# One PSUM bank for the attention product of both heads, a third bank for the key scores, and the normalization of a unit directly behind its last product

## The chip, the cores and the metric

The kernel runs as one program on the 8 cores of one Trainium2 chip. Every core computes 2 of the 16 sequences and talks to no other core. The metric is the time of one execution in device microseconds, taken on the slowest core. Engine names as the profile has them: PE is TensorE (PEld its weight loads), DVE is VectorE, ACT is ScalarE, POOL is GpSimd, SP is the queue that issues the DMAs.

## The reference

One transformer layer: attention with a compressed key/value, then a feed-forward layer with quantized activations and weights.

```
B, T, E = (2, 2048, 1024);  H, DH, DKV, DR = 16, 64, 256, 32
q_c = shape_heads(x @ Wq, DH);  q_r = _rope(shape_heads(x @ Wqr, DR))
latent = x @ Wkvd
k_c = shape_heads(latent @ Wku, DH);  v = shape_heads(latent @ Wvu, DH)
k_r = _rope(x @ Wkr), the same for all heads
scores = einsum('bhqd,bhkd->bhqk', [q_c, q_r], [k_c, k_r]) / sqrt(DH + DR), causal
m = max(scores);  exp_scores = exp(scores - m)
attn = exp_scores / (sum(exp_scores) + exp(lobo_log))
y = einsum('bhqk,bhkd->bhqd', attn, v);  x = x + (y over heads) @ Wo
x = x + ffn(layernorm(x)), hidden 1024, inner 4096, with rounded activations and weights
```

The input of the attention is layernorm(x) too. What the change touches is the row maximum, the exponentials, the product with v and the division.

## The kernel before

The program has a prologue and an attention stage for the first sequence, the same two for the second, and one feed-forward stage over all 32 tiles of 128 rows. Only the attention stages (`stage_attention`) are touched.

An attention stage goes through 8 pairs of heads (p, or P over both sequences), and each pair through 8 units: 4 blocks Q of 512 query rows times the 2 heads hd of the pair. A unit (Q, hd) is worked on twice:

- Row scores. Query rows on the partitions, keys along the free axis, only to find each row's maximum. Items (Q, hd, t, c): 4 row tiles t, and Q + 1 blocks c of 512 keys. PE writes S in PSUM bank n % 2 (`row_scores`, L789, with the mask matmul L795 on the diagonal), DVE reduces it (`maximum`, L896). A last small reduce (L901) ends the unit; POOL splits the maximum (`split`), PE transposes it (`transposed_maxima`, L854), ACT copies it into rows 96 to 127 of the query operand (L1005).
- Key scores. Keys on the partitions, 512 queries along the free axis, with the negated maximum now inside the operand. Items (Q, hd, j): 4Q + 4 key tiles j. PE writes bank 2 + n % 2 (`key_scores`, L805, mask L811), ACT takes the exponential into one of 12 slots of PT (`exponential`, L990), and PE multiplies PT with v, up to four 128x65 products an item (`product`, L841; column 65 gives the row sum). The products of a whole unit accumulate in one bank, 6 + hd, so the two heads use the banks in turn. Then DVE normalizes (`normalize`: den L915, reciprocal L921, the multiplication oS L925), and SP stores oS.

Beside these run the projections of the next pair's queries and keys (`project`, L208 into bank 5 and L215 into bank 4; DVE `q_times_table` L223; POOL `q_evict`; ACT `k_evict` L243), and work on the side: in the first sequence ACT sums the absolute values of the weights (L1025, 96 pieces) and DVE normalizes the input of the second (L935 to L953), in the second sequence POOL and ACT quantize the weights (L1096, L1032).

The order is written out by hand. Both streams have 80 items a pair, 640 a stage. Every engine runs one loop over steps x = 0 to 673, and at step x does what its table says: PE does row scores item x, key scores item x - 26 (LE), project item x - 18 (LX), the product of item x - 31 (LP), and, 6 steps (LT) behind the last row-score item of a unit, the transposes. DVE does maximum x, then what belongs to the input's statistics, then `q_times_table` for a projection that ended at x - 19, and last `normalize` for a unit whose last product was item x - 32, so one step behind that product. ACT does exponential x - 26, the copy L1005, `k_evict`, and the pieces on the side. Each engine works strictly in this order, so one wait holds all that is behind it. The waits that tie the engines together are these:

```
need(tensor, m_max, n - 1)       # row_scores(n): DVE is through with item n - 2
need(tensor, e_exp, n - 1)       # key_scores(n): ACT is through with item n - 2
tensor.wait_ge(e_exp, n + 1)     # product(n)
need(tensor, o_sb, 8 * (NPAIR * s + p) + 2 * Q + hd - 1)   # product, j == 0
vector.wait_ge(p_done, n + 1)    # normalize
```

The last products of the 8 units of a pair lie at positions 3, 7, 15, 23, 35, 47, 63 and 79 of the pair's 80 items, so there are 64 such ends a stage and 128 in all.

Of the kernel before, what the change touches and what calls it, by code (L numbers as in the profile page):

```python
# [26 lines left out]
NPAIR = H // 2  # L27
# [27 lines left out]
def build_program():  # L55
# [39 lines left out]
    def sem(name):  # L95
        return ctx.enter_context(nc.semaphore(name))
# [4 lines left out]
    def need(eng, s, n):  # L101
        if n > 0:
            eng.wait_ge(s, n)
# [492 lines left out]

    m_ps, m_max = sem("m_ps"), sem("m_max")
# [56 lines left out]
    def stage_attention(s):  # L654
# [36 lines left out]
        with nc.Block() as blk:  # L691
# [89 lines left out]
            def _(tensor):  # L781
# [18 lines left out]
                def key_scores(n, P, Q, hd, j):  # L800
                    off = max(0, 128 * (j - 4 * Q))
                    if j == 0:
                        tensor.wait_ge(m_row, 8 * P + 2 * Q + hd + 1)
                    need(tensor, e_exp, n - 1)
                    mm = tensor.matmul(  # L805
                        out=bank(2 + n % 2, 512, off),
                        lhsT=KT[P % 2][hd][:, 128 * j:128 * j + 128],
                        rhs=QT[P % 2][hd][:, 512 * Q + off:512 * (Q + 1)],
                        start=True, stop=(j < 4 * Q))
                    if j >= 4 * Q:  # L810
                        mm = tensor.matmul(  # L811
                            out=bank(2 + n % 2, off + 128, off),
                            lhsT=c_mask[:], rhs=c_ident[:], start=False,
                            stop=True)
                    mm.then_inc(e_ps, 1)
# [19 lines left out]
                def product(n, p, Q, hd, j):  # L835
                    tensor.wait_ge(e_exp, n + 1)
                    if j == 0:
                        need(tensor, o_sb,
                             8 * (NPAIR * s + p) + 2 * Q + hd - 1)
                    for t in range(max(0, j - 4 * Q), 4):  # L840
                        mm = tensor.matmul(  # L841
                            out=S[:, 512 * (6 + hd) + 65 * t:
                                  512 * (6 + hd) + 65 * t + 65],
# [17 lines left out]
                for x in range(NSTEP):  # L861
# [13 lines left out]
                    at = stream(x, LP)  # L875
                    if at:
                        product(NMAIN * s + x - LP, at[0], *e_items[at[1]])
# [8 lines left out]
            def _(vector):  # L886
# [20 lines left out]
                def normalize(n, p, Q, hd):  # L907
# [3 lines left out]
                    o3 = S[:, 512 * (6 + hd):512 * (6 + hd) + 260].rearrange(  # L911
# [53 lines left out]
                for x in range(NSTEP):  # L965
# [12 lines left out]
                    at = stream(x, LP + 1)  # L978
                    if at and at[1] in e_end:
                        normalize(NMAIN * s + x - LP - 1, at[0],  # L980
                                  *e_end[at[1]])

            @blk.scalar
            def _(scalar):
                def exponential(n, p, Q, hd, j):
                    off = max(0, 128 * (j - 4 * Q))
                    if n - NPT >= NMAIN * s:
# [4 lines left out]
                        in_=bank(2 + n % 2, 512, off),  # L992
# [447 lines left out]
```

## Time and profile before

| | us |
|---|---|
| three timed executions | 3051.35, 3180.38, 2879.03 (median 3051.35) |
| the profiled execution | 2876.73 |
| its span, slowest core (core 2) | 2875.2 |
| spans of the eight cores | 2862.4 to 2875.2 |
| prologue of the first sequence | about 0 to 108 |
| attention of the first sequence | about 108 to 728 |
| prologue of the second | about 728 to 793 |
| attention of the second | about 793 to 1392 |
| feed-forward stage | about 1392 to 2875 |

The views read are these: the page's busy shares; the windows view, which sums each engine's busy time in a stretch; the view of waits, which says which engine stood idle in front of which instruction and whose completion ended that; the groups of instructions by line with busy time, count and mean duration; and the timeline. A name such as "S L805 <- ACT PT L990" reads: the matmul at line 805 that writes S waited for ACT's line 990, which writes PT. An engine's rows overlap a little, since a row lasts until its writes are acknowledged: the distance from start to start is what an instruction costs its engine.

### The profile page before, as it was taken

The page shows a single profiled execution, that of the slowest core. Times are in us where ns is not written, and L with a number is a line of the kernel's source. Part 1 is how long each engine was busy: PE and PEld are TensorE (multiplying, and loading weights), DVE is VectorE, ACT ScalarE, POOL GpSimd, SP SyncE. Part 2 cuts the span into 40 slices and gives each one's busy share as a digit, 9 for nine tenths or more (in the row PEclk, how much of TensorE's full clock was granted, in tenths as well). Part 3 has the DMA queues.
Part 4 walks back from the last instruction along what each step waited for, and adds up shares of the span by engine and source line. Part 5 has one row for each costly group of instructions (what it writes and reads, how often), then busy time and mean ns, then how long its engine had stood idle before and what let it go on. Part 6 is the DMA issues. An engine that isn't in the chain of part 4 may idle for free.

```text
span 2875.2 us, 56585 instructions; the slowest of 8 cores (2862.4 to 2875.2 us)
## 1 busy us (share of the span) xinstructions
PE 2589.5 (90%) x16578; PEld 1302.0 (45%) x16578; DVE 1816.4 (63%) x3292; ACT 1277.5 (44%) x2154; POOL 591.6 (21%) x1044
## 2 busy tenths in 40 slices
PE   3888888888888888888599999999999999999997
PEld 1354454455445555554244444444444444444443
DVE  5787888787277877877265555555555555555552
ACT  2588888888468888888311111111121111211110
POOL 4433333332245555553000000000000000000000
PEclk9899999999989999999799999999999999999999
DMA  9455464548044444446522222322223322232221
GB/s 245 111 149 146 114 162 127 151 112 172 10 136 132 133 131 129 131 119 190 168 56 63 52 59 52 70 63 52 60 51 70 62 52 60 51 71 62 52 50 50
DMA packets 395810, 282.22 MB, mean 98 GB/s; under 512 B 312064, under 2 KB 353152, under 8 KB 394624
## 3 DMA queue, kind: packets, MB, share of 16 engines
q1 hardware_dynamic: 395520, 278.60, 38.8%
q8 instruction: 151, 2.47, 0.4%
q14 instruction: 139, 1.14, 0.1%
HBM read 175.78 MB, written 44.04 MB: 76 GB/s over the span
## 4 chain that ended last, share of the span: by engine, by line
PE 50%; DMA 1%; DVE 0%; issue 0%; ACT 0%; DVEq 0%; SPq 0%; ACTq 0%
PE psD L1246 15%; PE psG L1228 15%; PE psU L1228 15%; PE psO L1205 4%; DMA gqT<-gupq 0%; DMA xqT<-xq 0%; DMA aT<-a_scr 0%; DVE h L1313 0%; DVE xq L1324 0%; DVE fst L1283 0%; DVE osb L1374 0%; ACT L1257 0%; DVE x L1279 0%; DVE gup L1334 0%; DVE mx L1337 0%
## 5 line engine op out<-in xcount | busy, mean ns | idle before, releaser
L896 DVE TENSOR_REDUCE nmx<-S 128x1 f32<-128x512 f32 (+3 forms) x1280 | 751.4, 607 | 183.8 <-PE S L789 103.3
L990 ACT ACTIVATE PT<-S 128x512 bf16<-128x512 f32 (+3 forms) x1280 | 655.8, 531 | 196.1 <-PE S L805 90.1
L1269 ACT ACTIVATE gates<-psG,fg 128x1024 f32<-128x1024 f32 x128 | 142.6, 1114 | 1038.0 <-PE psG L1228 1037.6
L789 PE MATMUL S<-KT,QT 96*128 96x512 bf16 (+3 forms) x1280 | 453.7, 356 | 78.3 <-DVE nmx L896 63.7
L805 PE MATMUL S<-QT,KT 128*128 128x512 bf16 (+3 forms) x1280 | 446.4, 349 | 83.5 <-ACT PT L990 78.1
L1228 PE MATMUL psG<-w8g,xqT 128*128 128x512 fp8e4 x2048 | 465.8, 381 | 15.0 <-DMA xqT<-xq 15.0
L1228 PE MATMUL psU<-w8u,xqT 128*128 128x512 fp8e4 x2048 | 462.9, 379 | 0.0
L1246 PE MATMUL psD<-w8d,gqT 128*128 128x512 fp8e4 x2048 | 448.6, 380 | 12.8 <-DMA gqT<-gupq 12.8
L1334 DVE TENSOR_TENSOR gup<-psU,gates 128x1024 f32<-128x1024 f32 x128 | 156.7, 1225 | 429.6 <-PE psU L1228 429.6
L208 PE MATMUL S<-w8g,w8u 128*128 128x512 bf16 x1024 | 374.1, 381 | 6.1 <-DVE qtmp L223 5.9
L841 PEld LDWEIGHTS S<-V,PT 128*128 128x128 bf16 x4352 | 284.9, 97 | 191.2 <-issue 5.8
L841 PE MATMUL S<-V,PT 128*128 128x65 bf16 x4352 | 339.9, 194 | 0.1
L1228 PEld LDWEIGHTS psG<-w8g,xqT 128*128 128x128 bf16 x2048 | 200.9, 98 | 259.4 <-issue 19.9
L1246 PEld LDWEIGHTS psD<-w8d,gqT 128*128 128x128 bf16 x2048 | 200.6, 98 | 255.7 <-issue 15.1
L1228 PEld LDWEIGHTS psU<-w8u,xqT 128*128 128x128 bf16 x2048 | 200.4, 98 | 241.6
L805 PEld LDWEIGHTS S<-QT,KT 128*128 128x128 bf16 x1280 | 124.7, 97 | 178.8 <-issue 139.0
L789 PEld LDWEIGHTS S<-KT,QT 96*128 96x128 bf16 x1280 | 124.9, 98 | 131.8 <-issue 115.0
L238 POOL TENSOR_TENSOR QT<-qtmp,qswp 32x512 bf16<-32x512 f32 x128 | 161.3, 1260 | 18.9 <-POOL QT L236 6.5
L1337 DVE TENSOR_REDUCE mx<-gup 128x1 f32<-128x1024 f32 x128 | 156.2, 1220 | 13.6 <-DVE gup L1334 0.5
L233 POOL COPY qswp<-qtmp 32x512 f32<-32x512 f32 x128 | 78.0, 609 | 390.9 <-DVE qtmp L223 385.5
L1374 DVE SCALAR_TENSOR_TENSOR osb<-psD,fd,x 128x1024 f32<-128x1024 f32 x32 | 41.1, 1284 | 147.3 <-PE psD L1246 147.3
L208 PEld LDWEIGHTS S<-w8g,w8u 128*128 128x128 bf16 x1024 | 99.1, 97 | 75.8 <-issue 25.9
(101 smaller groups left out, 2408.2 us busy)
## 6 DMA issues: line engine op xcount, KB each, us to landing
wr<-wgT SPq DMA_DIRECT2D x64, 512.0 KB, 5.9
wr<-wuT SPq DMA_DIRECT2D x64, 512.0 KB, 4.6
wr<-wdT SPq DMA_DIRECT2D x64, 512.0 KB, 4.8
w8u<-wqp SPq DMA_DIRECT2D x16, 1024.0 KB, 8.8
fx<-x SPq DMA_DIRECT2D x32, 512.0 KB, 5.2
out<-osb SPq DMA_DIRECT2D x32, 512.0 KB, 5.6
w_scr<-w8o SPq DMA_DIRECT2D x96, 128.0 KB, 1.7
xb<-x SPq DMA_DIRECT2D x16, 512.0 KB, 6.0
```

The costliest lines, as they stand in the source:

```text
L208: return tensor.matmul(out=ps, lhsT=wqb[P % 2][:, a:a + 128], rhs=hT[:, T * k + 512 * c:T * k + 512 * (c + 1)], start=(k == 0), stop=(k == 7))
L238: gpsimd.tensor_tensor(q[64:96, cols], tq[64:96, :], qswp[64:96, :], ALU.add).then_inc(q_ev, 1)
L789: mm = tensor.matmul(out=bank(n % 2, w), lhsT=QT[P % 2][hd][0:96, 128 * i:128 * i + 128], rhs=KT[P % 2][hd][0:96, 512 * c:512 * c + w], st ...
L805: mm = tensor.matmul(out=bank(2 + n % 2, 512, off), lhsT=KT[P % 2][hd][:, 128 * j:128 * j + 128], rhs=QT[P % 2][hd][:, 512 * Q + off:512 * ...
L841: mm = tensor.matmul(out=S[:, 512 * (6 + hd) + 65 * t: 512 * (6 + hd) + 65 * t + 65], lhsT=pt(p, Q, hd, j, 128 * t, 128 * t + 128), rhs=V3 ...
L896: vector.tensor_reduce(out=nmx[U % 2][:, a:a + 1], in_=bank(n % 2, w), axis=AX.X, op=ALU.max, negate=True).then_inc(m_max, 1)
L990: scalar.activation(out=pt(p, Q, hd, j, off), in_=bank(2 + n % 2, 512, off), func=AF.Exp).then_inc(e_exp, 1)
L1228: mm = tensor.matmul(out=ps[:, 512 * n:512 * (n + 1)], lhsT=xqT[t % 2][:, 128 * k: 128 * k + 128], rhs=wsb[:, a:a + 512], start=(k == 0), ...
L1246: mm = tensor.matmul(out=psD[:, 512 * n:512 * (n + 1)], lhsT=gqT[:, 128 * k:128 * k + 128], rhs=w8d[:, a:a + 512], start=(k == 0), stop=(k ...
L1269: scalar.activation(out=gates[u % 2][:], in_=psG[:], func=AF.Silu, scale=fg[:, t:t + 1]).then_inc(f_gate, 1)
L1334: vector.tensor_tensor(gup[:, q4], psU[:], gates[u % 2][:], ALU.mult).then_inc(f_gup, 1)
L1337: vown.count(vector.tensor_reduce(out=mx[:, Q:Q + 1], in_=gup[:, q4], axis=AX.X, op=ALU.max, apply_absolute_value=True))
```

## The change

- All products go to bank 6, for both heads. The first product of a unit now waits for the normalization of the unit just before it, not of the one before that.
- Bank 7 becomes the third bank of the key scores: item n writes bank 2, 3 or 7 by n % 3, and waits for the exponential of item n - 3, not n - 2.
- The product stream leaves out the steps of a unit's items j = 0 and j = 1, does items 0 and 1 together at the step of j = 2, and items 2 and 3 together at the step of j = 3; from j = 4 on it is as before (`products_at`). The step of a unit's last product stays.
- DVE normalizes a unit at the step of its last product (x - LP), not one step later.

```
+    def products_at(n):
+
+        if not 0 <= n < NMAIN:
+            return ()
+        j = e_items[n % 80][2]
+        return {0: (), 1: (), 2: (n - 2, n - 1), 3: (n - 1, n)}.get(j, (n,))
@@ key_scores
-                    need(tensor, e_exp, n - 1)
+                    need(tensor, e_exp, n - 2)
                     mm = tensor.matmul(
-                        out=bank(2 + n % 2, 512, off),
+                        out=bank((2, 3, 7)[n % 3], 512, off),
@@ product
                     if j == 0:
                         need(tensor, o_sb,
-                             8 * (NPAIR * s + p) + 2 * Q + hd - 1)
+                             8 * (NPAIR * s + p) + 2 * Q + hd)
...
-                            out=S[:, 512 * (6 + hd) + 65 * t:
-                                  512 * (6 + hd) + 65 * t + 65],
+                            out=S[:, 3072 + 65 * t:3072 + 65 * t + 65],
@@ the loop of tensor
-                    at = stream(x, LP)
-                    if at:
-                        product(NMAIN * s + x - LP, at[0], *e_items[at[1]])
+                    for n in products_at(x - LP):
+                        p, i = divmod(n, 80)
+                        product(NMAIN * s + n, p, *e_items[i])
@@ the loop of vector
-                    at = stream(x, LP + 1)
+                    at = stream(x, LP)
                     if at and at[1] in e_end:
-                        normalize(NMAIN * s + x - LP - 1, at[0],
+                        normalize(NMAIN * s + x - LP, at[0],
                                   *e_end[at[1]])
@@ exponential
-                        in_=bank(2 + n % 2, 512, off),
+                        in_=bank((2, 3, 7)[n % 3], 512, off),
```

How the rows stand on PE, around steps 66 to 69 of the fourth pair of the first sequence, where a unit of block Q = 2 ends with item 35 and the next begins. L789 is the row score, L795 its mask, L805 the key score, L208 a projection, L841 the products. Before:

```order
L789 MATMUL S<-KT,QT 128x512 [waits m_max]
L805 MATMUL S<-QT,KT 128x512 [waits e_exp]
L208 MATMUL S<-w8g,w8u 128x512
L841 MATMUL S<-V,PT 128x65 [waits e_exp]
L789 MATMUL S<-KT,QT 128x128 [waits m_max]
L795 MATMUL S<-sb_c_mask,sb_c_ident 128x128
L805 MATMUL S<-QT,KT 128x512 [waits e_exp]
L208 MATMUL S<-w8g,w8u 128x512
L841 MATMUL S<-V,PT 128x65 [waits e_exp,o_sb]
L841 MATMUL S<-V,PT 128x65 x3
```

And now, with L796, L802, L812 and L848 as the same four lines, from the row-score item behind the last product to the first products of the new unit:

```order
L796 MATMUL S<-KT,QT 128x128 [waits m_max]
L802 MATMUL S<-sb_c_mask,sb_c_ident 128x128
L812 MATMUL S<-QT,KT 128x512 [waits e_exp]
L208 MATMUL S<-w8g,w8u 128x512
L796 MATMUL S<-KT,QT 128x512 [waits m_max]
L812 MATMUL S<-QT,KT 128x512 [waits e_exp]
L796 MATMUL S<-KT,QT 128x512 [waits m_max]
L812 MATMUL S<-QT,KT 128x512 [waits e_exp]
L848 MATMUL S<-V,PT 128x65 [waits e_exp,o_sb]
L848 MATMUL S<-V,PT 128x65 x3
L848 MATMUL S<-V,PT 128x65 [waits e_exp]
L848 MATMUL S<-V,PT 128x65 x3
```

Two steps have no products between row score and row score, and the first product stands behind the third row score of the new unit, with the second one directly behind it.

On DVE at the same place (L896 the maximum, L915, L921 and L925 the normalization, L223 the projection's multiplication). Before:

```order
L896 TENSOR_REDUCE nmx_1<-S 128x1 [waits m_negmax,m_split,m_ps]
L896 TENSOR_REDUCE nmx_1<-S 128x1 [waits m_ps] x3
L915 TENSOR_SCALAR den_0<-S,c 128x4 [waits p_done,o_sb]
L921 RECIPROCAL den_0<-den_0 128x4 [waits o_den]
L925 TENSOR_TENSOR oS_0<-S,den_0 128x256 [waits o_rec,o_out0]
L896 TENSOR_REDUCE nmx_1<-S 128x1 [waits m_ps]
L223 TENSOR_TENSOR qtmp<-S,w8u 128x512 [waits q_ps,q_evicted]
```

Now (L902, L921, L927 and L931 are the same lines):

```order
L902 TENSOR_REDUCE nmx_1<-S 128x1 [waits m_negmax,m_split,m_ps]
L902 TENSOR_REDUCE nmx_1<-S 128x1 [waits m_ps] x2
L921 TENSOR_SCALAR den_0<-S,c 128x4 [waits p_done,o_sb]
L927 RECIPROCAL den_0<-den_0 128x4 [waits o_den]
L931 TENSOR_TENSOR oS_0<-S,den_0 128x256 [waits o_rec,o_out0]
L902 TENSOR_REDUCE nmx_1<-S 128x1 [waits m_ps] x2
L223 TENSOR_TENSOR qtmp<-S,w8u 128x512 [waits q_ps,q_evicted]
```

The normalization has moved ahead of one maximum. At two of the eight ends of a pair (positions 7 and 47 of the items, steps 38 and 78) this puts it behind `q_times_table` with no maximum between. Before, on DVE around step 38:

```order
L223 TENSOR_TENSOR qtmp<-S,w8u 128x512 [waits q_ps,q_evicted]
L896 TENSOR_REDUCE nmx_1<-S 128x1 [waits m_ps]
L915 TENSOR_SCALAR den_1<-S,c 128x4 [waits p_done,o_sb]
L921 RECIPROCAL den_1<-den_1 128x4 [waits o_den]
L925 TENSOR_TENSOR oS_1<-S,den_1 128x256 [waits o_rec,o_out1]
```

Now:

```order
L223 TENSOR_TENSOR qtmp<-S,w8u 128x512 [waits q_ps,q_evicted]
L921 TENSOR_SCALAR den_1<-S,c 128x4 [waits p_done,o_sb]
L927 RECIPROCAL den_1<-den_1 128x4 [waits o_den]
L931 TENSOR_TENSOR oS_1<-S,den_1 128x256 [waits o_rec,o_out1]
L902 TENSOR_REDUCE nmx_1<-S 128x1 [waits m_ps] x8
```

The maximum that stood ahead of L915 is now one of the eight behind the normalization. No instruction of work is added or taken away on any engine, and the orders of ACT, POOL and SP stay as they were.

## Rows read from the trace of the kernel before

**Rows 1.** The page, part 1: busy us, share of the span, instructions.
```profile
PE 2589.5 (90%) x16578; PEld 1302.0 (45%) x16578; DVE 1816.4 (63%) x3292; ACT 1277.5 (44%) x2154; POOL 591.6 (21%) x1044
```
**Rows 2.** Windows view, first attention stage: length, busy us of PE, PEld, DVE, ACT, POOL.
```profile
125.00:400.00 275.00, 234.09 (x2110) 136.02 (x2109) 226.28 (x474) 222.16 (x430) 104.22 (x207) 0.98 0.53 139
```
**Rows 3.** Waits of the whole span: us in total, times, longest us.
```profile
PE S L805 <- ACT PT L990: 78.1, 132, 3.0
...
PE S L789 <- DVE nmx L896: 63.7, 117, 1.7
...
PE S L854 <- ACT KT L243: 15.9, 26, 0.7
```
**Rows 4.** Waits of PE in the first attention stage, window 125:730.
```profile
PE S L805 <- ACT PT L990: 43.3, 60, 3.0
```
**Rows 5.** Waits of PE in the second attention stage, window 790:1392.
```profile
PE S L805 <- ACT PT L990: 34.8, 72, 1.6
```
**Rows 6.** Timeline of PE: start, length, instruction, [idle before it].
```profile
386.67 0.38 PE L789 MATMUL S<-KT,QT 96*128 96x512 bf16 x1
386.89 0.38 PE L805 MATMUL S<-QT,KT 128*128 128x512 bf16 x1
387.11 0.38 PE L208 MATMUL S<-w8g,w8u 128*128 128x512 bf16 x1
387.32 0.28 PE L841 MATMUL S<-V,PT 128*128 128x65 bf16 x4
387.45 0.38 PE L789 MATMUL S<-KT,QT 96*128 96x512 bf16 x1
389.11 0.38 PE L805 MATMUL S<-QT,KT 128*128 128x512 bf16 x1 [1.28 <-ACT PT L990]
```
**Rows 7.** Timeline of ACT over the same stretch.
```profile
386.59 0.58 ACT L1005 CAST QT<-S 32x512 bf16<-32x512 f32 x1
387.19 1.06 ACT L1025 ACTIVATE wr<-wr 128x1024 f32<-128x1024 f32 x1
388.15 0.19 ACT L1025 ACTIVATION_READ_ACCUMULATOR wr<-wr 128x1 f32 x1
388.36 1.81 ACT L990 ACTIVATE PT<-S 128x512 bf16<-128x512 f32 x3
```
**Rows 8.** Timeline of PE: first and last of 28 waits for ACT over 0.77 us.
```profile
155.43 0.38 PE L805 MATMUL S<-QT,KT 128*128 128x512 bf16 x1 [1.28 <-ACT PT L990]
...
1375.59 0.32 PE L805 MATMUL S<-QT,KT 128*128 128x384 bf16 x1 [0.97 <-ACT PT L990]
```
**Rows 9.** Timeline of PE in the last steps of the second attention stage, no row scores left.
```profile
1384.84 0.38 PE L805 MATMUL S<-QT,KT 128*128 128x512 bf16 x1 [0.23 <-ACT PT L990]
```
**Rows 10.** Timeline of DVE around a normalization.
```profile
362.90 1.41 DVE L896 TENSOR_REDUCE nmx<-S 128x1 f32<-128x512 f32 x2
364.22 0.21 DVE L915 TENSOR_SCALAR den<-S,c 128x4 f32<-128x4 f32 x1
364.54 0.18 DVE L921 RECIPROCAL den<-den 128x4 f32<-128x4 f32 x1
364.89 0.42 DVE L925 TENSOR_TENSOR oS<-S,den 128x256 bf16<-128x256 f32 x1 [0.17 <-DVE den L921]
365.23 0.55 DVE L896 TENSOR_REDUCE nmx<-S 128x1 f32<-128x384 f32 x1
```
**Rows 11.** Timeline of PE behind that normalization: two row scores.
```profile
364.60 0.38 PE L789 MATMUL S<-KT,QT 96*128 96x512 bf16 x1
...
365.93 0.38 PE L789 MATMUL S<-KT,QT 96*128 96x512 bf16 x1 [0.56 <-DVE nmx L896]
```
**Rows 12.** Groups by line and form: count, busy us, mean ns, idle before.
```profile
L896 DVE TENSOR_REDUCE nmx<-S 128x1 f32<-128x512 f32 x896 | 605.8, 688 | 141.7 <-PE S L789 103.3 <-PE S L795 20.3 <-DVE nmv L941 1.7
...
L223 DVE TENSOR_TENSOR qtmp<-S,w8u 128x512 f32<-128x512 f32 x128 | 87.0, 682 | 20.1 <-PE S L208 20.0
```

More of the change, by code:

```diff
@@ L811, in key_scores @@
                         mm = tensor.matmul(
-                            out=bank(2 + n % 2, off + 128, off),
+                            out=bank((2, 3, 7)[n % 3], off + 128, off),
                             lhsT=c_mask[:], rhs=c_ident[:], start=False,
@@ L910, in normalize @@
                     h = 2 * p + hd
-                    o3 = S[:, 512 * (6 + hd):512 * (6 + hd) + 260].rearrange(
+                    o3 = S[:, 3072:3332].rearrange(
                         "q (i e) -> q i e", i=4)
```

## The prediction

> **What bounds the kernel now.** I read the page first, then the windows, the waits, the groups by line, and last the timeline at single places. On the page PE is busy for 90% of the span and DVE for 63% [rows 1]. That mixes two regimes. The change touches only the two attention stages, some 620 us and 600 us long; the feed-forward stage, over half the span, is the same code on the same data. So the question is what 1220 us of attention can give. There PE is busy for 234.1 of 275 us, DVE for 226.3 and ACT for 222.2 [rows 2]: three engines between 81% and 85%, none at its limit, all tied by buffers two deep. Such a pipeline loses time not to its slowest engine's work but to bursts: one engine is held up by something extra, the buffer runs out, the others stand still, and later they are late in turn.
>
> The waits name the two bursts. PE waited 78.1 us in 132 places for the exponential (L805 behind ACT L990), and 63.7 us in 117 places for the row maximum (L789 behind DVE L896) [rows 3]. The first is what a third bank for the key scores can touch. It is 78.1/2877 = 2.7% of the time, the ceiling of its gain as long as nothing else gets earlier by it. The second is what moving products and normalization can touch, either way.
>
> The timeline shows both. A step of PE without a wait is 0.78 us long (387.45 less 386.67) and its four products take 0.13 of it (387.45 less 387.32) [rows 6]. Then the key score stands until 389.11, 1.28 us idle [rows 6], since ACT did a copy (0.58), a weight piece (1.06) and its accumulator read (0.19) in a row before it came to the next exponential [rows 7]. On DVE, a maximum of 512 columns takes 0.69 us [rows 12] and the next instruction starts 0.09 before its end (364.22 against 362.90 + 1.41), so it costs 0.60; a normalization costs 1.01 (364.22 to 365.23) [rows 10]. The maximum behind it ends at 365.78, and the row score two items on starts at 365.93, after 0.56 us of idling and a handover of 0.15 [rows 10, 11].
>
> **The change part by part.** The sum is made against the profiled execution's 2876.7 us. Its span is 2875.2 us, and 1.5 us lie around it. It agrees with the fastest of the three timed runs (2879.0); their median, 3051.4, is 6% above it, and no row of the profile holds that difference, so the forecast is one for an execution like the profiled one.
>
> *Third bank for the key scores.* A key score now waits for the exponential of three items back. When ACT is held up, PE gets one more step in before it stands, so each wait shrinks by up to a step, 0.78 us. The 60 waits of the first stage add up to 43.3 us [rows 4], the 72 of the second to 34.8 [rows 5], so the mean wait (0.72 and 0.48) is shorter than a step and most could vanish. Two things stay. 28 waits are longer than 0.77 us, from 155.43 to 1375.59 [rows 8]; they hold 39.8 us in all, and 28 x 0.78 = 22 go, so 18 stay. The other: in the last 26 steps of each stage there are no row scores, PE needs far less than ACT, and waits such as the one at 1384.84 [rows 9] are ACT's own pace, which no buffer changes; I count 9 us. So 78 - 18 - 9 = 51 us go. Bounds: 0 (each wait comes back one step later because ACT hasn't caught up) and 78. ACT does catch up, since three exponentials take 1.81 us [rows 7] against 2.3 us for three steps of PE, so I take -51.
>
> *Products two steps later, normalization one step earlier.* No work is added, so the cost must be idling. Take a unit's end where PE and DVE are in step, with t = 0 at the row score of the step of the last product. A maximum starts 0.50 after its row score's start (0.38, and a handover). Before: the next maximum takes 1.28 to 1.88, the normalization lasts to 2.89, the maximum behind it ends at 3.58, and the row score that needs it starts at 3.73; PE would be there at 4 x 0.78 = 3.12, so it waits 0.61 (the trace's example: 0.56 [rows 11]). The fifth row score starts at 4.51. Now: the product ends at about 0.95 and reaches DVE at 1.1, just when the maximum is through, so the normalization runs 1.1 to 2.11; the next maximum ends at 2.80 and lets PE's third row score go at 2.95. PE, with two steps of only 0.65, is there at 2.08 and waits 0.87. Then it has two steps with 0.13 more each: the fifth row score starts at 2.95 + 1.82 = 4.77. That is 0.26 us later. The products that PE did while DVE was late are now done after the wait. The bounds are 0 (ends at which PE is the late one) and 128 x 0.26 = +33. At 0.61 for each of 128 ends the waits for DVE would be 78 us; they are 63.7 [rows 3], with small ones at other places among them. I take 80 ends: +21.
>
> *Behind q_times_table.* At 28 ends (two a pair in the 14 pairs that project) the normalization now follows the 0.60 of L223 (0.68 less the overlap [rows 12]) with no maximum between. The same reckoning: before, the fifth row score at 4.93; now 2.95 + 0.60 + 1.82 = 5.37. That is 0.44, or 0.18 beyond the 0.26 counted: 28 x 0.18 = +5, bounds 0 and +12.
>
> *Waits that lay on each other.* Where ACT held PE shortly behind a unit's end, DVE's lateness cost nothing. When ACT's wait goes, DVE's 0.4 to 0.6 us shows. The weight pieces come every 6 or 7 steps, so about half of the 28 long waits are within three steps of an end: 14 x 0.43 = +6, bounds 0 and +17.
>
> *The new order of normalize and product.* DVE now waits for the product of its own step, and the next maximum is queued behind it. If PE is held by ACT in that step, DVE stands too, and PE waits for that maximum two row scores on. With the third bank this is rare: +2, bounds 0 and 28 x 0.5 = +14. The first product's wait for the bank itself (`o_sb`) costs nothing, since PE gets to it only after a row score that needs a later maximum. SP's store waits for a normalization that now comes a step earlier, and costs nothing. The small reduce L901 and POOL's splitting lie 5 steps ahead of the transposes that need them, so a microsecond there is covered.
>
> The sum: -51 + 21 + 5 + 6 + 2 = -17 us, so 2860 us.
>
> One rule of the Trainium skill weighs on both halves. The traces show 1280 exponentials and 128 normalizations, with the costs above [rows 7, 10]. The page Perfetto Trace Analysis, section Matmuls, says that independent groups of matmuls should rotate through different PSUM banks, so that one is emptied while the next is computed. For the key scores the change follows this further; for the products it gives the rotation up. By the rule each of the 128 emptyings would stand bare; that is the third rival below, which is priced from rows alone.
>
> **The rivals.**
>
> *A. The bank's gain comes whole.* Waits for DVE don't grow, because PE, no longer thrown back by ACT, feeds DVE evenly. For it: DVE has 18% of idle time in the stage [rows 2]. Against it: a normalization is 1.01 us in one piece, and two row banks don't cover it. It gives -51, and perhaps half of the 18 left over too: 2815 to 2826, say 2822.
>
> *B. The wait only changes its name.* PE, further ahead, meets ACT at the next thing it needs from it: the transposes wait for the key copies (L854 behind ACT L243, 15.9 us in 26 places [rows 3]), and row scores wait for DVE. The idling at L805 goes, what it was moves to L854 and L789. For it: all three engines are above 80%. Against it: ACT's rate when it is behind. Net 0: 2877.
>
> *C. The single product bank makes it slower.* The place is the first four steps of a unit: the product bank must be emptied between two units, and in that time PE has nothing but scores to do, which run into the two row banks. Price: the whole 0.26 at 128 ends (+33), the 12 at L223, the 17 of waits laid bare; 62 in all, against a bank gain that is only what the mean wait loses if ACT's backlog comes back once, 78/2 = 39. That gives +23: 2900. It decides as soon as the third bank saves less than some 34 us. With no gain from the bank it would be 2939.
>
> **How the numbers follow.** My forecast, between 2840 and 2873: 0.55. A: 0.15. B: 0.15. C: 0.15. What a measurement of this kernel can tell from no change is about 2%, or 57 us: faster by more means under 2819, only the lower edge of A, 0.08; slower by more means over 2934, only C without any gain from the bank, 0.04; within 2%, 0.88. The range from 2812 to 2902 takes in A and C as priced and leaves out their ends.
>
> **What would show it.** In the changed kernel's waits, L812 behind ACT should fall from 78 to about 27 us, nearly all of it in the last 26 steps and in waits that follow a copy and a weight piece; if it stays over 50, the first term is wrong. The row scores' wait for DVE should rise from 64 to 90 or more, most of it at the third row score of a unit, with lengths near 0.87; if it stays at 64, A is right. The timeline should show the first product of a unit never waiting for the normalization. The sum of both waits should fall from 142 to about 120 us; the fall or rise of that sum in the attention stages is the whole effect, since the prologues and the feed-forward stage should keep their lengths to a microsecond or two. If DVE is found idle ahead of L921 in many places, the order of normalize and product costs what I called rare.

## The result and the profile after

| | before | changed |
|---|---|---|
| timed executions, us | 3051.35, 3180.38, 2879.03, 2881.00 | 2847.32, 2846.88, 2988.42, 2845.54 |
| median, us | 2966.18 | 2847.10 |
| profiled execution, us | 2876.73 | 2847.32 |
| spans of the cores, us | 2862.4 to 2875.2 | 2831.8 to 2845.8 |
| ratio, 95% interval | | 0.9884 [0.9855, 0.9913] |

Both kernels have executions some 5 to 10% longer, in which one die's granted clock is lower; the ratio leaves them out, and so does everything below. The change makes the kernel 1.2% faster, about 33 us of 2880. The forecast was 17 us, with a range of 2812 to 2902: the direction and the range held, and the gain was twice as large as forecast.

The page of the changed kernel, part 1, answers to [rows 1]:

```profile
PE 2579.0 (91%) x16578; PEld 1294.3 (45%) x16578; DVE 1813.6 (64%) x3292; ACT 1259.8 (44%) x2154; POOL 592.0 (21%) x1044
```

Its waits over the whole span (us in total, times, longest) answer to [rows 3]. L796 is the row score, L812 the key score, L860 the transposes:

```profile
PE S L796 <- DVE nmx L902: 120.2, 184, 3.1
...
PE S L812 <- ACT PT L996: 14.6, 17, 2.1
...
PE S L860 <- ACT KT L243: 7.9, 12, 0.7
```

The wait for the exponential is nearly gone, 78.1 to 14.6 us. The wait for the row maximum has doubled, 63.7 to 120.2. The two together fell by 7 us only, the transposes' wait by 8, and the time by 29. Part of the rest is idling that the view doesn't list: a matmul row lasts 0.38 us while the next one can start 0.22 behind it [rows 6], so the first 0.16 us of such a wait are covered by the row before it. The three lines hold 275 waits before and 213 now; 62 x 0.16 = 10 us (an estimate), as much as PE's busy time has fallen (2589.5 to 2579.0). 7, 8 and 10 make 25 of the 29 us. Adding up listed waits therefore tells less than comparing lengths. From the first maximum's start to the last exponential's end (median of the eight cores), the two attention stages last 620.1 and 593.2 us before and 602.6 and 575.9 now, so 35 us less in all. What lies behind them is the same code and reads 1484.7 and 1487.3 us.

The place of [rows 6, 7], now. PE, at the same step:

```profile
385.00 0.38 PE L796 MATMUL S<-KT,QT 96*128 96x512 bf16 x1 [0.53 <-DVE nmx L902]
385.21 0.38 PE L812 MATMUL S<-QT,KT 128*128 128x512 bf16 x1
385.43 0.38 PE L208 MATMUL S<-w8g,w8u 128*128 128x512 bf16 x1
385.65 0.40 PE L848 MATMUL S<-V,PT 128*128 128x65 bf16 x8
385.89 0.38 PE L796 MATMUL S<-KT,QT 96*128 96x512 bf16 x1
```

and ACT, busy with the weight piece meanwhile:

```profile
384.25 1.06 ACT L1031 ACTIVATE wr<-wr 128x1024 f32<-128x1024 f32 x1
385.22 0.19 ACT L1031 ACTIVATION_READ_ACCUMULATOR wr<-wr 128x1 f32 x1
385.43 2.07 ACT L996 ACTIVATE PT<-S 128x512 bf16<-128x512 f32 x4
```

The key score at 385.21 goes without a wait, where there were 1.28 us. In its place stands a wait of 0.53 for DVE, one matmul earlier, because this is also the place of a unit's end: the eight products in a row at 385.65 are the two items done together. And the place of [rows 10, 11], DVE and then PE:

```profile
360.59 0.21 DVE L921 TENSOR_SCALAR den<-S,c 128x4 f32<-128x4 f32 x1
360.91 0.18 DVE L927 RECIPROCAL den<-den 128x4 f32<-128x4 f32 x1
361.26 0.42 DVE L931 TENSOR_TENSOR oS<-S,den 128x256 bf16<-128x256 f32 x1 [0.17 <-DVE den L927]
361.60 1.15 DVE L902 TENSOR_REDUCE nmx<-S 128x1 f32<-128x512 f32 x2
```

```profile
360.95 0.33 PE L796 MATMUL S<-KT,QT 96*128 96x384 bf16 x1
...
362.43 0.38 PE L796 MATMUL S<-KT,QT 96*128 96x512 bf16 x1 [0.71 <-DVE nmx L902]
```

The third row score behind the end waits, 0.71 us here, where the fourth waited 0.56 before. The prediction's reckoning of an end had said 0.87 and 0.61. Over the whole trace (core 5), 120 of the 184 waits for DVE stand before the third row score behind an end; they hold 100 of the 120.2 us, 0.84 each. That is the place and the length that the prediction gave. Before the change (core 2), 46 ends had their wait at the fourth row score (0.68 us each), and at 34 it stood in front of the row score of the end's own step (0.61).

### The profile page after: what moved, and what is told of

Read it like the earlier page. It is cut to its first block, busy times and chain, and to the rows that moved or that the text cites. A ratio compares the mean times of both kernels' runs of the same rounds, so it can differ in the third digit from the quotient of the medians.

```text
span 2845.8 us, 56585 instructions; the slowest of 8 cores (2831.8 to 2845.8 us)
## 1 busy us (share of the span) xinstructions
PE 2579.0 (91%) x16578; PEld 1294.3 (45%) x16578; DVE 1813.6 (64%) x3292; ACT 1259.8 (44%) x2154; POOL 592.0 (21%) x1044
## 4 chain that ended last, share of the span: by engine, by line
PE 51%; DMA 1%; DVE 0%; issue 0%; ACT 0%; DVEq 0%; SPq 0%; ACTq 0%
PE psD L1252 16%; PE psG L1234 16%; PE psU L1234 15%; PE psO L1211 4%; DMA gqT<-gupq 0%; DMA xqT<-xq 0%; DMA aT<-a_scr 0%; DVE h L1319 0%; DVE xq L1330 0%; DVE fst L1289 0%; DVE osb L1380 0%; ACT L1263 0%; DVE gup L1340 0%; DVE x L1285 0%; DVE fmv L1305 0%
## 5 line engine op out<-in xcount | busy, mean ns | idle before, releaser
L902 DVE TENSOR_REDUCE nmx<-S 128x1 f32<-128x512 f32 (+3 forms) x1280 | 752.4, 607 | 152.4 <-PE S L796 84.1
L996 ACT ACTIVATE PT<-S 128x512 bf16<-128x512 f32 (+3 forms) x1280 | 638.5, 534 | 182.0 <-PE S L812 94.8
L796 PE MATMUL S<-KT,QT 96*128 96x512 bf16 (+3 forms) x1280 | 452.4, 355 | 132.9 <-DVE nmx L902 120.2
L812 PE MATMUL S<-QT,KT 128*128 128x512 bf16 (+3 forms) x1280 | 445.9, 349 | 15.9 <-ACT PT L996 14.6
L208 PE MATMUL S<-w8g,w8u 128*128 128x512 bf16 x1024 | 374.9, 382 | 5.3 <-DVE qtmp L223 4.7
L848 PEld LDWEIGHTS S<-V,PT 128*128 128x128 bf16 x4352 | 254.4, 97 | 159.6 <-issue 7.0
L848 PE MATMUL S<-V,PT 128*128 128x65 bf16 x4352 | 298.6, 194 | 0.6 <-DVE oS L931 0.4
L796 PEld LDWEIGHTS S<-KT,QT 96*128 96x128 bf16 x1280 | 124.6, 97 | 242.9 <-issue 222.1
L812 PEld LDWEIGHTS S<-QT,KT 128*128 128x128 bf16 x1280 | 125.0, 98 | 75.0 <-issue 30.0
L208 PEld LDWEIGHTS S<-w8g,w8u 128*128 128x128 bf16 x1024 | 99.6, 97 | 77.6 <-issue 26.1
```

Of the source, the lines that this page charges most:

```text
L208: return tensor.matmul(out=ps, lhsT=wqb[P % 2][:, a:a + 128], rhs=hT[:, T * k + 512 * c:T * k + 512 * (c + 1)], start=(k == 0), stop=(k == 7))
L796: mm = tensor.matmul(out=bank(n % 2, w), lhsT=QT[P % 2][hd][0:96, 128 * i:128 * i + 128], rhs=KT[P % 2][hd][0:96, 512 * c:512 * c + w], st ...
L812: mm = tensor.matmul(out=bank((2, 3, 7)[n % 3], 512, off), lhsT=KT[P % 2][hd][:, 128 * j:128 * j + 128], rhs=QT[P % 2][hd][:, 512 * Q + of ...
L848: mm = tensor.matmul(out=S[:, 3072 + 65 * t:3072 + 65 * t + 65], lhsT=pt(p, Q, hd, j, 128 * t, 128 * t + 128), rhs=V3[:, H * j + 2 * p + h ...
L902: vector.tensor_reduce(out=nmx[U % 2][:, a:a + 1], in_=bank(n % 2, w), axis=AX.X, op=ALU.max, negate=True).then_inc(m_max, 1)
L996: scalar.activation(out=pt(p, Q, hd, j, off), in_=bank((2, 3, 7)[n % 3], 512, off), func=AF.Exp).then_inc(e_exp, 1)
```

## The experiments

All ratios are to the kernel before, run on the same chip beside each experiment, which was at 2880 us throughout; 0.001 is 2.9 us. Two theories stood at the start. Theory 1: the third bank is worth far more than forecast, and the product edits cost some 45 us. Theory 2: the bank's gain is near the forecast, the added waits for DVE are the waits for ACT in another place, and the product edits are nearly free.

### The edits apart

**e1_two_key_banks**, the changed kernel without the third bank:

```
-                    need(tensor, e_exp, n - 2)
+                    need(tensor, e_exp, n - 1)
...
-                        out=bank((2, 3, 7)[n % 3], 512, off),
+                        out=bank(2 + n % 2, 512, off),
... and the same bank in the mask's matmul and in the exponential
```

> The changed kernel with the key scores back in two banks (2 and 3, waiting for the exponential two items back); the single product bank, the late products and the early normalization stay. Theory 1 (the bank is worth more than forecast, some 75 us, and the product edits cost some 45 us, since PE's waits for DVE grew by 56 us): 20 to 45 us slower than before. Theory 2 (the grown waits for DVE are the old waits for ACT under another name, laid bare by the bank, and the product edits cost almost nothing): within 8 us of before, and the row scores' wait for DVE stays near 64 us.

Measured: 1.0042 [1.0027, 1.0056], 12 us slower than before. Its waits on core 5:

```profile
PE S L796 <- DVE nmx L902: 99.8, 162, 1.4
PE S L812 <- ACT PT L996: 64.0, 123, 2.8
```

So the product edits, with the single product bank among them, cost 12 us (8 to 16 by the interval), and the bank on top of them gives 1.0042 - 0.9884 = 0.0158, or 45 us; the two intervals together leave some 9 us either way. Neither theory had it whole: the price lies between the two. Of the growth of the waits for DVE from 64 to 120 us, 36 come with the product edits and 20 with the bank. Theory 2's guess that the wait would stay near 64 was wrong.

This is one order of taking the change apart: the edits first, the bank on top. No run has the third key bank without the product edits, since bank 7 is free only with them. A price of the edits that PE's waits for ACT still covered in e1 would stand inside the 45.

**e3_defer_only** is the kernel before with `products_at` and its loop, and nothing else of the change.

> The kernel before with only the product stream changed: no products at a unit's items 0 and 1, two products at items 2 and 3. Two product banks, two key banks, normalization one step later, as before. Theory 1 and the term of the prediction: 15 to 33 us slower than before (0.26 us at 80 to 128 unit ends). Theory 2: under 8 us.

Measured: 1.0022 [1.0012, 1.0033], 6 us slower. **e4_normalize_early** is the kernel before with only this:

```
-                    at = stream(x, LP + 1)
+                    at = stream(x, LP)
                     if at and at[1] in e_end:
-                        normalize(NMAIN * s + x - LP - 1, at[0],
+                        normalize(NMAIN * s + x - LP, at[0],
```

> The kernel before with only the normalization moved to the step of the unit's last product. The prediction's terms for it (behind q_times_table, and DVE waiting for the product of its own step): 0 to 15 us slower, with DVE idle ahead of the first instruction of the normalization grown by no more than 15 us. Rival: DVE does the normalization in time in which it would have waited for the next row score, so up to 20 us faster.

Measured: 1.0010 [0.9999, 1.0021], 3 us slower, if at all. The waits of e3 (first two rows) and of e4 (the other two):

```profile
PE S L812 <- ACT PT L997: 87.7, 146, 2.9
PE S L796 <- DVE nmx L903: 57.3, 125, 1.6
```

```profile
PE S L789 <- DVE nmx L896: 87.2, 187, 1.6
PE S L805 <- ACT PT L990: 68.4, 137, 3.1
```

The reader is to see how freely a wait moves. Late products alone lower the wait for DVE (63.7 to 57.3) and raise that for ACT (78.1 to 87.7), presumably since two short steps bring PE to the key scores sooner (no run separates this). The early normalization alone raises the wait for DVE by 23.5 us and lowers that for ACT by 9.7 and the transposes' by 9, and costs 3 us, if anything. Apart, the two edits cost 9 us; together, and with the single product bank that neither e3 nor e4 has, 12.

**e2_third_row_bank** gives bank 7 to the row scores instead:

```
-                    need(tensor, m_max, n - 1)
+                    need(tensor, m_max, n - 2)
...
-                        out=bank(n % 2, w),
+                        out=bank((0, 1, 7)[n % 3], w),
... and the same bank in the mask's matmul and in the maximum; the key scores as in e1
```

> The changed kernel with the freed bank 7 given to the row scores (banks 0, 1, 7, waiting for the maximum three items back) and the key scores back in two banks. Both theories: the row scores' wait for DVE falls from 120 us to under 45, since a normalization costs 1.01 us and a third bank gives one step of 0.65 to 0.78 more. Theory 1: the ACT waits stay near 78, total 15 to 30 us faster than before. Theory 2 (one engine's wait takes the name of the other's): the ACT waits grow to 110 or more, and the total is within 10 us of before.

Measured: 0.9912 [0.9899, 0.9925], 25 us faster than before and 37 faster than e1.

```profile
PE S L812 <- ACT PT L996: 106.8, 164, 2.8
...
PE S L796 <- DVE nmx L902: 6.0, 23, 0.5
```

The mirror image of the change: the wait for DVE goes almost wholly, and the one for ACT rises from 64 in e1 to 107. Both expectations hold in part, the total as in theory 1 and the waits nearly as in theory 2 (which had said 110 or more).

### Was the price hidden, or too high?

The prediction had priced the product edits at 28 us (21 for the late products with the early normalization, 5 behind q_times_table, 2 for the new order), and they cost 12. They could have been hidden under PE's waits for ACT. **e12_before_short_abs** and **e13_two_key_banks_short_abs** are the kernel before and e1 with ACT's longest burst cut. They leave out the sum over all but 8 of a piece's 1024 columns, so the scale of the quantized weights is not the reference's:

```
-                            out=wr[c % 4][:], in_=wr[c % 4][:], func=AF.Abs,
+                            out=wr[c % 4][:, 0:8],
+                            in_=wr[c % 4][:, 0:8], func=AF.Abs,
```

> The kernel before, with ACT's sum of absolute weights (first attention stage, 96 pieces) taken over 8 columns of each piece instead of 1024, so that the pieces cost ACT some 0.3 us and not 1.2; the output scale of the weights is therefore not the reference's. Of the 44 us of waits for ACT in the first stage about half should go, and the total be 10 to 25 us faster than before. The second stage is unchanged.

> The changed kernel with two key banks (as in the first experiment) with the same shortened sums. If the waits for ACT hid part of the price of the product edits, the price shows more fully here: the first stage is 12 to 20 us longer than that of the kernel before with shortened sums, against 8 us with the full sums. If they hid nothing, the difference in the first stage stays at 6 to 10 us, and the prediction's price was simply too high at the ends themselves.

Measured: 0.9956 [0.9942, 0.9971] and 0.9968 [0.9947, 0.9989]. By the ratios the edits cost 0.0012, some 3 us, in intervals that leave anything from nothing to 11 us. From the first maximum's start to the last exponential's end, the first stage lasts 606.3 us in e12 and 609.4 in e13 (median of eight cores); before and in e1 it lasts 620.1 and 626.8. So the price in the first stage is 3 us with the short pieces and 7 with the full ones: the weight pieces of the first stage hid nothing of it. The second stage, whose work on the weights is as before, differs by 5 us between e12 and e13 and by 4 between before and e1. Other waits for ACT are left, 51.7 us in e12 and 46.4 in e13, so the pair does not show that nothing at all is hidden.

What the reckoning had overlooked is that the ends aren't alike. I measured, in the traces of before and e1, the time from the row score of an end's step to the sixth row score behind it, over six pairs of the second stage. The ends at steps 38 and 78 got dearer, by 0.43 and 0.34 us, as reckoned (0.44). The ends at steps 34 and 46 got cheaper, by 0.19 and 0.32. The other four changed by -0.02, 0.08, 0.30 and 0.06. The mean is 0.09, or 11 us over 128 ends, where the prediction had 28 us. The two ends behind q_times_table alone make 28 x 0.39 = 11 us, all of it. The other six, for which the prediction had 0.26 each, come to nothing on average (in the first stage too), though single ones do not. Step 38 first. DVE before, then in e1:

```profile
1043.88 0.68 DVE L223 TENSOR_TENSOR qtmp<-S,w8u 128x512 f32<-128x512 f32 x1
1044.63 0.69 DVE L896 TENSOR_REDUCE nmx<-S 128x1 f32<-128x512 f32 x1
1045.24 0.21 DVE L915 TENSOR_SCALAR den<-S,c 128x4 f32<-128x4 f32 x1
```

```profile
1052.45 0.68 DVE L223 TENSOR_TENSOR qtmp<-S,w8u 128x512 f32<-128x512 f32 x1
1053.12 0.22 DVE L921 TENSOR_SCALAR den<-S,c 128x4 f32<-128x4 f32 x1
...
1054.14 1.69 DVE L902 TENSOR_REDUCE nmx<-S 128x1 f32<-128x512 f32 x3
```

In e1 no maximum gets between the two long pieces, and PE stands in front of its third row score for 0.95 us:

```profile
1054.97 0.27 PE L796 MATMUL S<-KT,QT 96*128 96x256 bf16 x1 [0.95 <-DVE nmx L902]
```

Step 34, DVE before, then in e1:

```profile
1114.17 0.17 DVE L901 TENSOR_REDUCE nm<-nmx 128x4 f32<-128x12 f32 x1
1114.34 0.22 DVE L915 TENSOR_SCALAR den<-S,c 128x4 f32<-128x4 f32 x1
```

```profile
1122.96 0.42 DVE L931 TENSOR_TENSOR oS<-S,den 128x256 bf16<-128x256 f32 x1 [0.17 <-DVE den L927]
1123.30 0.68 DVE L902 TENSOR_REDUCE nmx<-S 128x1 f32<-128x512 f32 x1
1124.09 0.17 DVE L907 TENSOR_REDUCE nm<-nmx 128x4 f32<-128x12 f32 x1
```

Before, the small reduce of the row-score unit stood straight ahead of the normalization, and the end cost PE one wait of 0.92 us (first row). In e1 a maximum lies between them, and the wait is 0.67:

```profile
1116.19 0.22 PE L789 MATMUL S<-KT,QT 96*128 96x128 bf16 x1 [0.92 <-DVE nmx L896]
```

```profile
1124.13 0.38 PE L796 MATMUL S<-KT,QT 96*128 96x512 bf16 x1 [0.67 <-DVE nmx L902]
```

Step 46 is another case. There PE waits for ACT, before and in e1, and that wait is shorter in e1:

```profile
1052.68 0.32 PE L805 MATMUL S<-QT,KT 128*128 128x384 bf16 x1 [1.25 <-ACT PT L990]
```

```profile
1061.24 0.32 PE L812 MATMUL S<-QT,KT 128*128 128x384 bf16 x1 [0.88 <-ACT PT L996]
```

Over the six pairs the wait for ACT at this end falls from 1.09 to 0.86 us, and the waits for DVE from 0.37 to 0.18. PE comes to it later, having lost time at step 38, and finds ACT further on: here a part of the price does lie under a wait for ACT. This reading rests on the traces alone; no run removes that wait.

The change trades collisions on DVE: it makes two a pair and undoes the one at step 34. I had counted only those it makes. **e14_late_at_two_ends** is e1 with the normalization one step later at the ends of items 7 and 47 only:

```
-                    at = stream(x, LP)
-                    if at and at[1] in e_end:
...
+                    for lag in (LP, LP + 1):
+                        at = stream(x, lag)
+                        if (at and at[1] in e_end and
+                                (at[1] in (7, 47)) == (lag > LP)):
... normalize with x - lag
```

> The changed kernel with two key banks, with the normalization one step later at only two of the eight ends of a pair, those at items 7 and 47 (steps 38 and 78), where the change had put it straight behind q_times_table. In the traces of the first experiment these two ends are the ones that cost 0.34 to 0.47 us each, while the ends at steps 34 and 46 gained 0.2 to 0.3, since there the change takes the normalization away from the small reduce L907 and the next q_times_table. If the collision is what the product edits cost, the total is 4 to 10 us faster than the first experiment: ratio to before 1.001 to 1.003, and row scores behind step 38 wait 0.3 us less each. If the empty steps are the cost (the prediction's 0.26 us an end), it stays at 1.004.

Measured: 1.0016 [1.0004, 1.0029], 7 us faster than e1 by the ratios, whose intervals overlap from 1.0027 to 1.0029; by the lengths of the two attention stages (median of the cores) it is 4 us. The waits, on core 4:

```profile
PE S L796 <- DVE nmx L902: 76.0, 140, 1.4
PE S L812 <- ACT PT L998: 66.5, 125, 2.8
...
PE S L848 <- DVE oS L931: 13.0, 30, 0.8
```

The wait for DVE falls from 100 to 76 us, 13 of which come back in front of the products. Behind step 38 the same six steps take 0.19 us less than in e1, in the first stage 0.27. So the place of the normalization at two ends of eight held some 4 to 7 of the 12 us.

### The empty steps with three banks

**e7_defer_one_step**, **e6_no_deferral** and **e5_normalize_late** vary the changed kernel itself. e7 and e6 are one line each, e5 puts the normalization back to `LP + 1`:

```
-        return {0: (), 1: (), 2: (n - 2, n - 1), 3: (n - 1, n)}.get(j, (n,))
+        return {0: (), 1: (n - 1, n)}.get(j, (n,))       # e7
+        return (n,)                                      # e6
```

> The changed kernel with products 0 and 1 together at the step of item 1, and all others at their own steps (one empty step, not two). By hand the fifth row score behind an end comes at 4.51 us, 0.26 earlier than in the changed kernel: by the prediction's sizing 21 to 33 us faster than the changed kernel (ratio 0.977 to 0.981); by the sizing that the runs with two key banks showed (12 us for all product edits, not 34), 5 to 10 us faster (ratio about 0.986).

> The changed kernel with every product at its old step, so that a new unit's first product meets the single bank's normalization at once. If the wait for the bank is what the late products are for, PE stands about 0.8 us in front of L848 at up to 128 ends, and the total is 20 us or more slower than the changed kernel (ratio to before over 0.995). If PE would have stood in front of the third row score anyway (the reckoning: fifth row score at 4.69 against 4.77 us), the wait only changes its line, and the total is within 8 us of the changed kernel.

> The changed kernel with the normalization back one step behind the last product (third key bank, single product bank and late products stay). By the prediction's reckoning the fifth row score behind a unit's end comes 0.13 us earlier at some 80 ends and 0.18 at 28 more, so 15 us faster than the changed kernel: ratio to before 0.983. By theory 2 (the places where PE waits are interchangeable, as moving the normalization alone cost 3 us) it is within 5 us of the changed kernel: ratio 0.987 to 0.990.

Measured: e7 0.9831 [0.9803, 0.9859], e6 0.9991 [0.9974, 1.0007], e5 0.9862 [0.9830, 0.9894]. One empty step is 15 us better than two by the ratios (their intervals overlap a little; by the lengths of the attention stages it is 12), none is 31 worse: nearly the whole gain of the change, 33 us, is lost. The waits of e7 (two rows) and e6 (two rows):

```profile
PE S L796 <- DVE nmx L902: 45.4, 175, 1.0
PE S L848 <- DVE oS L931: 39.5, 92, 3.2
```

```profile
PE S L848 <- DVE oS L931: 119.9, 124, 2.1
...
PE S L796 <- DVE nmx L902: 16.9, 58, 1.0
```

In e6 PE stands before the bank 124 times for 0.97 us; with 128 ends that is nearly every one. That the wait would only change its line, as the reckoning had it, was wrong. In e7 it stands 85 us in all for DVE, not 120. e5 gives 6 us, too little for its interval and that of the change to tell apart; its expectation of 15 is not borne out.

**e10_defer_one_two_banks** is e7's line in e1.

> The changed kernel with two key banks, as in the first experiment, and one empty step in place of two. The second empty step costs 13 us with three key banks. If that price is hidden by the waits for ACT when there are two (PE would have stood there anyway; this is what made the prediction's price for the late products too high), the gain over the first experiment is under 6 us: ratio to before 1.002 or more. If it is the same 13 us with two banks, ratio about 0.9995, and the prediction's miss has another cause.

Measured: 1.0018 [0.9997, 1.0038], 7 us faster than e1. The two expectations were 1.002 or more (the price is partly hidden by waits for ACT) and 0.9995 (it is not); the interval holds the first and ends just short of the second. That leans to a hidden part and does not prove it.

### One ring in place of fixed shares

**e8_ring_of_five** takes the five banks of both kinds of scores as one ring, in the order in which PE writes them:

```
+    RING = (0, 1, 2, 3, 7)
+    def row_bank(n):
+        return RING[2 * (n % NMAIN) % 5]
+    def key_bank(n):
+        return RING[(2 * (n % NMAIN + LE) + 1) % 5]
... and these two in place of the bank wherever a score is written or read
@@ row_scores
-                    need(tensor, m_max, n - 1)
+                    if n % NMAIN < LE + 3:
+                        need(tensor, m_max, n - 4)
+                    else:
+                        tensor.wait_ge(e_exp, n - LE - 2)
@@ key_scores
-                    need(tensor, e_exp, n - 2)
+                    if n % NMAIN + LE - 2 < NMAIN:
+                        tensor.wait_ge(m_max, n + LE - 1)
+                    else:
+                        need(tensor, e_exp, n - 4)
```

> The changed kernel with banks 0, 1, 2, 3 and 7 as one ring for row scores and key scores in turn: a row score waits for the exponential three steps back, a key score for the maximum two steps back. PE then has 2.7 steps of room ahead of ACT (3 in the changed kernel, 2 before) and 2.3 ahead of DVE (2 in both). If both bursts matter and are what holds PE, the waits for DVE fall from 120 to about 80 us, those for ACT rise from 15 to 30 or less, and the total is 10 to 25 us faster than the changed kernel (ratio 0.980 to 0.985). If one engine's wait only takes the other's name, the total is within 5 us of the changed kernel.

Measured: 0.9779 [0.9747, 0.9810], median 2817.9 us, 30 us faster than the changed kernel. In its waits the row score (L807) now waits for ACT and the key score (L826) for DVE:

```profile
PE S L826 <- DVE nmx L916: 86.6, 137, 1.9
...
PE S L807 <- ACT PT L1010: 24.7, 38, 2.3
```

87 and 25 us, as expected (80 and under 30); the gain is somewhat over what was given. **e9_ring_defer_one** adds e7's line to it, **e11_ring_normalize_late** the later normalization.

> The ring of five banks together with the one empty step (products 0 and 1 at the step of item 1). If the 13 us that the one empty step gave on the changed kernel are a gain of its own, 8 to 15 us faster than the ring alone (ratio 0.973 to 0.975). If both only filled the same wait for DVE, within 4 us of the ring (ratio 0.977 to 0.979).

> The ring of five banks with the normalization one step behind the last product. On the changed kernel this gave 6 us. If the place of the normalization matters by its collision with q_times_table at 28 ends, 4 to 8 us faster than the ring (ratio 0.975 to 0.9765); if a ring with 2.3 steps of room ahead of DVE takes that up, within 3 us of it.

Measured: e9 0.9752 [0.9736, 0.9767], 2808 us; e11 0.9777 [0.9764, 0.9791], no difference from the ring. e9 gives 8 us beyond e8, but the intervals overlap, so the last step is likely rather than shown. It is the fastest version, 2.5% faster than before and, by the ratios, 1.3% faster than the changed kernel.

## Why the prediction was half right

- *What bounds the kernel.* Right: bursts on ACT and DVE seen through two-deep buffers. One more bank, so one step of some 0.8 us of room, moved 45 us with the work unchanged.
- *Third bank, -51 us, and 6 us of waits laid bare.* Right in size: the two make -45, and e1 against the changed kernel gives -45, with 9 us either way. The sum is better than its parts, and in this there is luck. From e1 to the changed kernel (core 5 of both) the waits for ACT fall by 49 us, but the waits for DVE grow by 20, not by 6. What makes up for it is the idling that the view does not list, which the prediction had not counted: 84 waits fewer, x 0.16 = 13 us (an estimate). In the end 14.6 us of waits for ACT are left and not 27. The long waits shrank by about a full microsecond each, not by 0.78, and the waits of the last steps went in part too (10.6 to 5.0 us), which I had called ACT's own pace.
- *Products two steps later, normalization one step earlier, +21 us.* This is the step that failed. The direction was right, the size was not: all product edits with two banks cost 12 us, where the terms add up to 28, and the late products alone 6. One end, reckoned with a full step of products on either side, stood for all, at 0.26 us. In the traces the six kinds of end away from q_times_table run from -0.32 to +0.30 us and average to nothing. At step 34 the move undoes a collision with the small reduce; at step 46 the lateness falls in part under a wait for ACT. Why the other four come out as they do is open.
- *Behind q_times_table, +5.* Right: the reckoning of 0.44 us for such an end (0.26 and 0.18) was right to 0.1, and at two banks these 28 ends carry nearly the whole price, 11 us. Moving the normalization back there takes off 0.15 to 0.27 an end (e14), where the reckoning had 0.18.
- *The new order, +2.* In line with e4: all of the early normalization costs 3 us or nothing.
- *The net.* -45 + 12 = -33 us instead of -45 + 28 = -17. A net of two large terms of opposite sign takes the error of each in full, and 16 us in the smaller one doubled the result.
- *The rivals.* A's price (2822) wasn't reached. B is in part true of the waits (of the wait for ACT 64 us went, 57 came back at the row scores, but the transposes' wait, where B looked too, fell by 8) and wrong for the time. C's mechanism is real, as e6 shows (0.9991), where it takes back 31 of the change's 33 us, but two empty steps avoid it. The Trainium skill's rule that independent groups of matmuls rotate through the banks (Perfetto Trace Analysis, section Matmuls) is borne out on both sides by these numbers: 45 us gained where it was followed further, and nearly 1 us bare at 124 of 128 ends in e6, where it was given up without a cover.
- *What was to be seen.* The first products do not wait for the bank (two waits over 0.15 us in the changed trace): right. The waits for DVE over 90 us, most at the third row score and near 0.87 us: right (0.84). That the fall of the summed waits would be the whole effect: wrong, 7 us of 29.

What stays open: how much of the price of the product edits lies under waits for ACT. With two key banks the second empty step costs some 7 us (e10), with three 12 to 15 (e7), which speaks for a hidden part; the intervals are too wide to settle it. If it is so, the bank's 45 us hold some of the edits' price, and the split into -45 and +12 is that of this order of steps.

## What to carry to other kernels

Price a move in a hand-ordered pipeline at every place where it applies, not at a typical one, and count the collisions that it undoes as carefully as those that it makes. When several engines are at 80% and take turns in holding one, a buffer more for either can be worth about the same (45 and 37 us here), part of the wait taken away appears elsewhere, and only the length of the stage tells what was gained. Before giving a spare buffer to one consumer, try one ring over both (29 us more here): each can then use it when it is the late one.

## What the runs showed that I had not expected

- A ring of five banks over two streams was better than three and two in either division: 2818 us against 2847 (three for the key scores) and 2854 (three for the row scores), with the same number of banks and the same order of work.
- Taking two thirds of ACT's time out of the weight pieces (119 us to 38) gave 13 us (e12); one more bank, with no work removed, gave 45.
- A wait's idling in the profile is some 0.16 us short on PE each time it follows a 512-column matmul, since that row lasts 0.38 us and the next can start after 0.22. Over the 275 waits of the kernel before that would be some 40 us which no line shows (an estimate).
